# A fused attention, S5 and MLP kernel: S5 and MLP outputs computed in token order, gates read as rows, start and end written out anew

## The chip, the cores and the metric

The kernel runs on one core of a Trainium2 chip. The metric is the device time of one execution in microseconds; the median of three runs of the kernel before is 281.63 us (281.59 to 282.11). The engines that the text speaks of are TensorE (PE in the rows; PEld is its weight load), VectorE (DVE), ScalarE (ACT), GpSimd (POOL) and SyncE (SP), which here only issues DMAs.

## The reference

For each of 8 batches, x is 256 tokens by 256 features. A graph attention layer comes first, then a conditioned S5 (state space) and MLP layer. Cut to what matters:

```
# layer 0: attention over the first 20 tokens as keys, 16 heads, d = 0 and 1
self_feat = [x, q] @ W_self.T + b_self
for d in 0, 1:
    aff = (query . key) / 4, masked where the labels are empty, + label bias
    output += softmax(aff) @ kv, through Wout[d] + bout[d]
y = x + relu(self_feat + output)
# layer 1, with shift/scale/gate vectors from the condition t, per batch and feature
u  = _ln(y) * (1 + scale_a) + shift_a
s5 = 2 * Re(scan(u @ B_bar) @ C) + D_diag * u            # scan along the tokens
y2 = y + gate_a * s5
m  = (_ln(y2) * (1 + scale_f) + shift_f) through the second conditioning
out = y2 + gate_f * (gelu(m @ W1 + b1) @ W2 + b2)
```

The products that need precision are split: an operand is rounded to a high part (`_h`) and a low part (`_l`), and three products (high by high, low by high, high by low) are added, in `three`.

## The kernel before

Each engine has its own program, written out in order by hand; semaphores tie them together. A batch passes through three phases: A (features, queries, scores, softmax, attention; it ends with `residual`, which writes y), B (the first normalisation, S5, the second normalisation) and C (MLP). In a *turn*, phase A of batch u+2, phase B of u+1 and phase C of u are interleaved; a turn's arguments are `(un, ua, ub, uc)`, un being the batch whose inputs are loaded. A prologue does phase A of batches 0 and 1 and phase B of batch 0 together with the preparation of the weights. Six turns follow (`turn`, L1067 for TensorE), then `turn_bc` (B of batch 7, C of 6) and `turn_c` (C of 7). Batch u's MLP therefore begins at `mlp_up(u, 0)`, and the first turn's is `mlp_up(0, 0)`.

An engine executes strictly in the order of its program, so an instruction that waits holds all behind it. What decides the places around the change is:

- **MLP output.** `mlp_down` (L1042) puts out features on partitions and tokens along the row (weights stationary). ScalarE's `mlp_output` (L725) applies the gate and bias, which are then one scalar per partition. TensorE's `mlp_transposes` (L1059) turn the result into token order, and `result` (L1359) on VectorE adds y2. `mlp_transposes` stand last in a turn, ahead of `rowsums` and `features` of the next.
- **S5 output.** `s5_out` (L1007) also puts features on partitions. `skip_term` (L533, GpSimd) makes D·gate·u; `gated` (L1335, VectorE) combines both into aT; `s5_transposes` (L1015) turn it, and `s5_residual` adds y.
- **Bank FEAT.** `features(ua)` overwrites the bank that `residual(ua-1)` reads, so it waits for `y_ready` (L884).
- **Buffers.** `vo`, the attention's values, lies in the buffer of the normalised rows `ln` (L228). `normalize(0, 0)` so waits until all eight batches' values are stored to DRAM (L1309).
- **Weights.** w1 and w2 (1 MB each) are rounded by ScalarE whole (`high_part`), and their low parts are taken whole: w1's on VectorE, w2's on GpSimd.
- **SyncE** issues nearly all loads and stores. From batch 2 on, the keys' blocks (`key_blocks`, 8 DMAs) wait for the scores of the batch before; the value rows of batches 1 to 7 come in one set of 6 DMAs.

## Time and profile before

| | |
|---|---|
| median of 3 runs | 281.63 us |
| the profiled execution, its own time | 282.09 us |
| its span, first to last instruction | 280.2 us |
| mean granted TensorE clock | 0.967 |
| busy: PE, VectorE, ScalarE, GpSimd | 246.9, 200.8, 167.3, 103.3 us |
| mlp_up(0, 0) starts | 78.68 us |
| batch 7's attention products all issued | 241.06 us |

The span is 1.9 us shorter than the profiled execution's time. The trace's time 0 is its first instruction. In the lists of single instructions, a PE instruction's length is its latency; products issued back to back overlap, so what they cost is the distance from one start to the next. A granted clock of 1.00 is 2.4 GHz, 0.50 would be 1.2 GHz.

### The profile page before, as it was taken

The page shows a single profiled execution, that of the slowest core. Times are in us where ns is not written, and L with a number is a line of the kernel's source. Part 1 is how long each engine was busy: PE and PEld are TensorE (multiplying, and loading weights), DVE is VectorE, ACT ScalarE, POOL GpSimd, SP SyncE. Part 2 cuts the span into 40 slices and gives each one's busy share as a digit, 9 for nine tenths or more (in the row PEclk, how much of TensorE's full clock was granted, in tenths as well). Part 3 has the DMA queues.
Part 4 walks back from the last instruction along what each step waited for, and adds up shares of the span by engine and source line. Part 5 has one row for each costly group of instructions (what it writes and reads, how often), then busy time and mean ns, then how long its engine had stood idle before and what let it go on. Part 6 is the DMA issues. An engine that isn't in the chain of part 4 may idle for free.

```text
span 280.2 us, 5073 instructions
## 1 busy us (share of the span) xinstructions
PE 246.9 (88%) x1854; PEld 233.4 (83%) x1854; DVE 200.8 (72%) x427; ACT 167.3 (60%) x308; POOL 103.3 (37%) x175
## 2 busy tenths in 40 slices
PE   0889989364899999999999999999999999698894
PEld 0686979354789899999999999999899999697694
DVE  0568787579488958895989598958895798647430
ACT  2039454330488775877686678667865875472481
POOL 5745850623541264126313631463056305210100
PEclk9999997975999999999999999999999999979999
DMA  5995297493130006000500150015002000010001
GB/s 141 390 429 190 41 304 251 144 262 121 40 105 3 2 1 182 4 2 16 167 3 0 40 144 5 0 37 147 3 0 55 23 0 2 1 40 0 7 31 40
DMA packets 21403, 23.64 MB, mean 84 GB/s; under 512 B 12082, under 2 KB 16691, under 8 KB 20995
## 3 DMA queue, kind: packets, MB, share of 16 engines
q1 hardware_dynamic: 20416, 22.34, 25.9%
q10 hardware_dynamic: 962, 0.98, 1.2%
q8 instruction: 15, 0.25, 0.4%
q14 instruction: 10, 0.07, 0.1%
HBM read 18.30 MB, written 4.72 MB: 82 GB/s over the span
## 4 chain that ended last, share of the span: by engine, by line
PE 62%; DVE 19%; DMA 7%; SPq 6%; ACT 3%; issue 3%; ACTq 0%; POOL 0%; DVEq 0%
PE ps L858 13%; PE ps L859 11%; PE ps L860 11%; PE ps L982 6%; DMA vo<-ln 5%; PE ps L995 3%; PE ps L953 3%; PE ps L1004 2%; DMA stage<-in_wselfq 2%; SPq L368 2%; DVE bu L1320 2%; DVE bu L1330 2%; SPq L381 2%; DVE soft L1277 2%; DVE z L1325 2%
## 5 line engine op out<-in xcount | busy, mean ns | idle before, releaser
L501 POOL TENSOR_TENSOR soft<-soft,srec 128x640 f32<-128x640 f32 x16 | 20.4, 1278 | 67.2 <-DVE srec L1285 67.1
L858 PE MATMUL ps<-m_h,w_h 128*128 128x256 f32 x128 | 38.6, 302 | 2.7 <-DVE m_l L1352 2.7
L858 PE MATMUL ps<-gl_h,w_h 128*128 128x256 f32 x128 | 37.4, 292 | 1.8 <-DVE soft L1277 1.1
L860 PE MATMUL ps<-m_h,w_l 128*128 128x256 f32 x128 | 36.3, 283 | 0.0
L859 PE MATMUL ps<-m_l,w_h 128*128 128x256 f32 x128 | 36.2, 283 | 0.0
L860 PE MATMUL ps<-gl_h,w_l 128*128 128x256 f32 x128 | 36.2, 283 | 0.0
L859 PE MATMUL ps<-gl_l,w_h 128*128 128x256 f32 x128 | 36.2, 282 | 0.0
L720 ACT ACTIVATE late<-ps,small 128x256 f32<-128x256 f32 x64 | 26.7, 471 | 12.9 <-PE ps L860 12.9
L858 PEld LDWEIGHTS ps<-gl_h,w_h 128*128 128x128 f32 x128 | 24.4, 191 | 4.3 <-DVE soft L1277 3.1
L858 PEld LDWEIGHTS ps<-m_h,w_h 128*128 128x128 f32 x128 | 24.6, 192 | 3.3 <-issue 3.1
L1357 DVE TENSOR_TENSOR gl_l<-late,gl_h 128x512 fp32r<-128x512 f32 x32 | 21.4, 686 | 7.0 <-ACT gl_h L723 7.0
L859 PEld LDWEIGHTS ps<-m_l,w_h 128*128 128x128 f32 x128 | 24.6, 192 | 0.2
L860 PEld LDWEIGHTS ps<-m_h,w_l 128*128 128x128 f32 x128 | 24.6, 192 | 0.0
L859 PEld LDWEIGHTS ps<-gl_l,w_h 128*128 128x128 f32 x128 | 24.5, 191 | 0.0
L860 PEld LDWEIGHTS ps<-gl_h,w_l 128*128 128x128 f32 x128 | 24.4, 191 | 0.0
L687 ACT ACTIVATE pT<-ps 128x640 f32<-128x640 f32 x16 | 11.3, 704 | 21.4 <-PE ps L953 21.4
L940 PE MATMUL ps<-kbd,qT 128*128 128x160 f32 x128 | 23.4, 309 | 0.0
L982 PE MATMUL ps<-vbd,pT 128*128 128x112 f32 (+1 forms) x160 | 21.9, 288 | 1.2 <-ACT pT L687 1.2
L982 PEld LDWEIGHTS ps<-vbd,pT 128*128 128x128 f32 x160 | 20.6, 204 | 1.6 <-ACT pT L687 1.0
L723 ACT ACTIVATE gl_h<-late 128x512 fp32r<-128x512 f32 x32 | 20.2, 632 | 1.0
L940 PEld LDWEIGHTS ps<-kbd,qT 128*128 128x128 f32 x128 | 20.5, 198 | 0.0
L536 POOL TENSOR_TENSOR gdu<-uT,cur_a 128x512 f32<-128x512 f32 x8 | 9.1, 1138 | 28.9 <-ACT uT L695 28.9
(205 smaller groups left out, 703.8 us busy)
## 6 DMA issues: line engine op xcount, KB each, us to landing
adj<-in_adj SPq DMA_DIRECT2D x8, 440.0 KB, 3.4
vo<-ln SPq DMA_DIRECT2D x8, 320.0 KB
xT<-in_xT SPq DMA_DIRECT2D x8, 256.0 KB, 3.6
late<-in_wmod SPq DMA_DIRECT2D x1, 2048.0 KB, 11.1
x<-in_x SPq DMA_DIRECT2D x8, 256.0 KB, 4.0
stage<-in_w SPq DMA_DIRECT2D x2, 1024.0 KB, 6.4
out<-res SPq DMA_DIRECT2D x8, 256.0 KB, 3.7
vo_rows<-vo SPq DMA_DIRECT2D x4, 392.0 KB, 5.2
```

What stands on the lines that cost most here:

```text
L501: pool.tensor_tensor(soft[:, t], soft[:, t], srec[:, t].unsqueeze(2).broadcast_to([P, D * H, M]), ALU.mult).then_inc(probs_ready, 1)
L536: pool.tensor_tensor(gdu[:], uT[:], cur_a[:, 6:6 + KT].unsqueeze(2).broadcast_to([P, KT, N]), ALU.mult)\
L687: act.activation(pT[:, t], ps[:, PROB:PROB + 2].rearrange("p b n -> p (b n)")[:, 0:NC * P], ACT.Copy)\
L720: act.activation(gl[:, k], bank((PROB, B7)[q % 2], 2, N)[:, k % 2], ACT.Gelu_apprx_tanh, bias=b12[:, k:k + 1]).then_inc(gelu_s, 1)
L723: act.activation(gl_h[:, 2 * q:2 * q + 2], gl[:, 2 * q:2 * q + 2], ACT.Copy).then_inc(gl_hs, 1)
L858: pe.matmul(out, wh, xh, start=first, stop=False, skip_group_check=True)
L859: pe.matmul(out, wh, xl, start=False, stop=False, skip_group_check=True)
L860: return pe.matmul(out, wl, xh, start=False, stop=last, skip_group_check=True)
L940: last = pe.matmul(out[:, k * HB * M:(k + 1) * HB * M], qT[:, d, k, rows_t], kbd[:, u % 2, d, k].rearrange("p h m -> p (h m)"), start=Fals ...
L953: last = pe.transpose(ps[:, PROB + c // 4, c % 4 * P:(c % 4 + 1) * P], soft[:, t].rearrange("p h m -> p (h m)")[:, c * P:(c + 1) * P], ident)
L982: last = pe.matmul(out, pT[:, t, c * P:(c + 1) * P], values, start=False, stop=t == NT - 1 and c == NC - 1, skip_group_check=True)
L1357: dve.tensor_tensor(gl_l[:, two], gl[:, two], f32(gl_h[:, two]), ALU.subtract).then_inc(gl_ls, 1)
```

## The change

Nothing of what is computed changes; the layout of two outputs, the engine of some steps and the order of all five programs do.

- `mlp_down` takes the activations as stationary operand and w2 as moving one, so that its output has tokens on partitions. The gate is then a row along the features. `mlp_output` and `mlp_transposes` go; `gate_output` (VectorE) multiplies by the gate row.
- `s5_out` does the same, with C already multiplied by the gate row (`gated_weights`, GpSimd). The skip term enters by four transposes into the same accumulator (`s5_skip`), ahead of `s5_out`; `gated` and `s5_transposes` go.
- The gate rows of all batches are built once: three groups of columns, one transpose, a copy, a DMA to DRAM (`gates`), and a DMA of 384 KB per batch that repeats a batch's rows on all partitions (`load_gates`).
- `keep_y2` moves from ScalarE to GpSimd and adds the bias row there.
- `vo` has its own buffer; the wait at `normalize(0, 0)` goes. Each batch's values are stored and loaded in its own turn (`copies_of_values`, `value_rows`), 7 more DMAs a turn on SyncE.
- w1 and w2 are rounded in quarters, and `mlp_up(0, q)` and `mlp_down(0, q)` wait for one quarter each.
- The prologue, the first turn, the sixth turn and the end are written out, each in an order of its own; the four turns between follow a new `turn`. In it, `mlp_up(uc, 1)` and `(uc, 2)` precede the queries, `mlp_up(uc, 3)` precedes both scores, and `label_float` moves behind the last `transposed`.

```diff
+        vo = sb("label_values", [GR, B // GB, D * F])
-        vo = ln[0:GR, :].rearrange("p n t f -> p n (t f)")
...
+            def gated_weights(u):
+                waited(pool, c_ready, u)
+                pool.wait_ge(grow_loaded[u % 3], 16 * (u // 3 + 1))
...
+                pool.tensor_tensor(cwg[:], cw[:], grow[:, u % 3, 0], ALU.mult).then_inc(cwg_ready, 1)
+            def keep_y2(u):
+                pool.wait_ge(y2_ready, u + 1)
+                pool.wait_ge(res_ready, GIVEN + u)
+                pool.wait_ge(grow_loaded[u % 3], 16 * (u // 3 + 1))
+                pool.tensor_tensor(y2_kept[:], y2[:], grow[:, u % 3, 2].unsqueeze(1).broadcast_to([P, NT, F]),
+                                   ALU.add).then_inc(kept_s, 1)
...
             def turn(un, ua, ub, uc):
-                take_mlp_params(ub)
+                label_weights(ua)
+                gated_weights(ub)
                 take_s5_params(ub)
-                label_weights(ua)
-                take_gate(uc)
                 rstd_of(ub, 0)
                 skip_term(ub)
+                x_parts(un)
+                keep_y2(uc)
                 probabilities(ua, 0)
                 value_blocks(ua)
                 probabilities(ua, 1)
                 rstd_of(ub, 1)
-                if un is not None:
-                    x_parts(un)
+                take_mlp_params(ub)
...
+            def s5_skip(u):
+                pe.wait_ge(gdu_ready, u + 1)
+                pe.wait_ge(bu_turned, 3 * (u + 1))
                 for t in range(NT):
                     for k in range(KT):
+                        pe.matmul(bank(B6, NT, F)[:, t, k * P:(k + 1) * P], gdu[:, k, t * P:(t + 1) * P], ident,
+                                  start=t == 0 and k == 0, stop=False, is_transpose=True, skip_group_check=True)
+            def s5_out(u):
+                pe.wait_ge(cwg_ready, u + 1)
+                pe.wait_ge(cz_s, u + 1)
+                for t in range(NT):
+                    last = pe.matmul(bank(B6, NT, F)[:, t], cz[:, t * P:(t + 1) * P], cwg[:], start=False,
+                                     stop=t == NT - 1, skip_group_check=True)
...
+                for t in range(NT):
+                    rows_t = slice(t * P, (t + 1) * P)
                     for k in (2 * q, 2 * q + 1):
-                        last = three(ps[:, SCORE + f, 0:N], w2_h[:, k, cols], w2_l[:, k, cols], gl_h[:, k],
-                                     gl_l[:, k], k == 0, k == FT - 1)
+                        last = three(ps[:, SCORE + t, 0:F], gl_h[:, k, rows_t], gl_l[:, k, rows_t], w2_h[:, k],
+                                     w2_l[:, k], k == 0, k == FT - 1)
...
             def normalize(u, n):
-                if u == 0 and n == 0:
-                    dve.wait_ge(vo_stored, 16 * B)
...
+            def gate_output(u):
+                dve.wait_ge(kept_s, u + 1)
+                for t in range(NT):
+                    dve.wait_ge(ff_ready, NT * u + t + 1)
+                    dve.tensor_tensor(ffg[:, t], ps[:, SCORE + t, 0:F], grow[:, u % 3, 1], ALU.mult)
...
                 sums(ua, 0)
-                gated(ub)
+                label_counts(un)
+                s5_residual(ub)
                 sums(ua, 1)
-                s5_residual(ub)
                 statistics(ub, 1)
                 aggregate(ub, 1)
+                gate_output(uc)
                 normalize(ub, 1)
+                result(uc)
                 residual(ua)
...
                 mlp_low(ub)
-                result(uc)
```

**TensorE, where one middle turn ends and the next begins.** Before (L982 are the attention's products, L995 the second normalisation's transposes, L1063 `mlp_transposes`, L875 the first two products of `rowsums`, behind which two more and `features` follow):

```order
L995 MATMUL ps<-const,ln 128x128 x4
L982 MATMUL ps<-vbd,pT 128x112 x2
L982 MATMUL ps<-vbd,pT 128x2x64
L982 MATMUL ps<-vbd,pT 128x112 x2
L1063 MATMUL ps<-const,late 128x128 x4
L875 MATMUL ps<-x_h,ones_r 128x256
L875 MATMUL ps<-x_l,ones_r 128x256
```

and in the changed kernel, whose numbers for the same are L1100, L1087 and L973:

```order
L1100 MATMUL ps<-const,ln 128x128 x4
L1087 MATMUL ps<-vbd,pT 128x112 x2
L1087 MATMUL ps<-vbd,pT 128x2x64
L1087 MATMUL ps<-vbd,pT 128x112 x2
L973 MATMUL ps<-x_h,ones_r 128x256
L973 MATMUL ps<-x_l,ones_r 128x256
```

The four transposes between the last attention product and `rowsums` are gone.

**VectorE, from the shift of the scores to the second normalisation of a middle turn.** Before (L1275/L1277 `shift`, L1283/L1285 `sums`, L1340 `gated`, L1346 `s5_residual`, L1298/L1304 statistics):

```order
L1275 TENSOR_REDUCE smax<-ps 128x32
L1277 TENSOR_TENSOR soft<-ps,smax 128x640
L1357 TENSOR_TENSOR gl_l<-late,gl_h 128x512
L1283 TENSOR_REDUCE ssum<-soft 128x32
L1285 RECIPROCAL srec<-ssum 128x32
L1340 SCALAR_TENSOR_TENSOR late<-ps,cur_a,gdu 128x256 x2
L1283 TENSOR_REDUCE ssum<-soft 128x32
L1285 RECIPROCAL srec<-ssum 128x32
L1346 TENSOR_TENSOR late<-ps,y 128x512
L1298 BN_STATS st<-late 128x6 x2
L1304 BN_AGGR mv<-st 128x2 x2
L1312 TENSOR_SCALAR ln<-late,mv,rstd 128x256 x2
```

and in the changed kernel (L1394 `label_counts`, L1482 `s5_residual`, L1499 `gate_output`):

```order
L1421 TENSOR_REDUCE smax<-ps 128x32
L1423 TENSOR_TENSOR soft<-ps,smax 128x640
L1493 TENSOR_TENSOR gl_l<-late,gl_h 128x512
L1429 TENSOR_REDUCE ssum<-soft 128x32
L1431 RECIPROCAL srec<-ssum 128x32
L1394 TENSOR_REDUCE count<-adj 128x80
L1482 TENSOR_TENSOR late<-ps,y 128x512
L1429 TENSOR_REDUCE ssum<-soft 128x32
L1431 RECIPROCAL srec<-ssum 128x32
L1444 BN_STATS st<-late 128x6 x2
L1450 BN_AGGR mv<-st 128x2 x2
L1499 TENSOR_TENSOR late<-ps,grow 128x256 x2
```

`gated` is gone from between the two sums, `label_counts` and `s5_residual` stand there instead, and `gate_output` precedes the normalisation.

**ScalarE in the prologue, around the rounding of w1.** Before (L662 `features_high(1)`, L781 `high_part("w1")`, L687 the copies of the transposed probabilities of batch 0, L667 `features_full(1)`):

```order
L662 ACTIVATE sf_h<-ps 128x512
L781 ACTIVATE w_h<-stage 128x2048
L687 ACTIVATE pT<-ps 128x640 x2
L667 ACTIVATE sf<-ps 128x512
L679 ACTIVATE addT<-ps 128x256
```

and in the changed kernel (L814 the quarters of w1, L723, L728, L748 the other three):

```order
L814 ACTIVATE w_h<-stage 128x2x256
L723 ACTIVATE sf_h<-ps 128x512
L814 ACTIVATE w_h<-stage 128x2x256
L728 ACTIVATE sf<-ps 128x512
L814 ACTIVATE w_h<-stage 128x2x256 x2
L748 ACTIVATE pT<-ps 128x640 x2
```

The first quarter now stands ahead of `features_high(1)`, and all four stand ahead of the copies.

## Rows read from the trace of the kernel before

**Rows 1.** Busy time by stretch: length, engines, clock, DMA share, GB/s.

```profile
51.50:78.68 27.18, 16.27 (x90) 14.46 (x91) 17.31 (x32) 7.65 (x13) 12.60 (x13) 0.81 0.51 128
78.68:104.07 25.39, 24.87 (x200) 24.17 (x201) 20.21 (x44) 19.90 (x38) 9.96 (x12) 1.00 0.11 30
104.07:131.50 27.43, 27.10 (x220) 26.29 (x219) 22.28 (x48) 19.87 (x38) 10.48 (x13) 1.00 0.18 48
213.80:241.06 27.26, 26.93 (x219) 26.13 (x218) 22.28 (x48) 18.45 (x35) 9.10 (x12) 1.00 0.07 21
241.06:264.16 23.10, 18.50 (x127) 16.56 (x125) 14.38 (x34) 11.10 (x24) 3.59 (x9) 0.93 0.04 12
```

**Rows 2.** The list of instructions at a turn's end: start, length, engine, line.

```profile
158.76 0.60 PE L1063 MATMUL ps<-const,late 128*128 128x128 f32 x4
...
158.96 0.69 DVE L1291 SCALAR_TENSOR_TENSOR y<-ps,x 128x512 f32<-128x512 f32 x1 [1.95 <-PE ps L982]
...
159.70 0.39 PE L858 MATMUL ps<-x_h,wself_h 128*128 128x256 f32 x1
```

**Rows 3.** The same list, TensorE within a turn, around two waits.

```profile
136.73 0.28 PE L860 MATMUL ps<-m_h,w_l 128*128 128x256 f32 x1
137.12 0.36 PE L858 MATMUL ps<-sf_h,wq_h 128*128 128x256 f32 x1
...
147.06 1.03 PE L1012 MATMUL ps<-late,cw 128*128 128x256 f32 x4
148.31 0.38 PE L858 MATMUL ps<-gl_h,w_h 128*128 128x256 f32 x1 [0.22 <-DVE soft L1277]
...
155.57 0.71 PE L953 MATMUL ps<-const,soft 128*128 128x128 f32 x5
```

**Rows 4.** The same list, VectorE in that turn.

```profile
133.40 1.06 DVE L1248 TENSOR_REDUCE count<-adj 128x80 f32<-128x880 int32 x1
...
146.58 0.82 DVE L1275 TENSOR_REDUCE smax<-ps 128x32 f32<-128x640 f32 x1
...
151.47 0.78 DVE L1340 SCALAR_TENSOR_TENSOR late<-ps,cur_a,gdu 128x256 f32<-128x256 f32 x2
...
153.01 0.35 DVE L1285 RECIPROCAL srec<-ssum 128x32 f32<-128x32 f32 x1
```

**Rows 5.** Groups by line and form: count, busy, mean ns, idle before.

```profile
L501 POOL TENSOR_TENSOR soft<-soft,srec 128x640 f32<-128x640 f32 x16 | 20.4, 1278 | 67.2 <-DVE srec L1285 67.1
...
L470 POOL TENSOR_TENSOR x_l<-xT,x_h 128x512 fp32r<-128x512 f32 x6 | 7.7, 1290 | 6.9 <-ACT x_h L651 6.9
```

**Rows 6.** The list of instructions in the prologue.

```profile
39.75 1.91 ACT L781 ACTIVATE w_h<-stage 128x2048 fp32r<-128x2048 f32 x1 [0.84 <-DMA stage<-in_w]
...
52.21 4.50 POOL L614 TENSOR_TENSOR w_l<-stage,w_h 128x2048 fp32r<-128x2048 f32 x1
54.17 3.01 DVE L1312 TENSOR_SCALAR ln<-y,mv,rstd 128x256 f32<-128x256 f32 x2 [3.11 <-DMA vo<-ln]
...
57.00 1.05 PE L995 MATMUL ps<-const,ln 128*128 128x128 f32 x4 [3.92 <-DVE ln L1312]
```

**Rows 7.** Line L1312: count, shortest, median and longest in ns.

```profile
L1312 DVE TENSOR_SCALAR ln<-y,mv,rstd x16: 402/407/2690, 54.2 to 244.6; 128x256 f32<-128x256 f32 x16
```

**Rows 8.** The chain that ended last: start, length, what.

```profile
66.77 2.05 PE ps L1012 x4
...
92.21 0.86 PE ps L1012 x4
...
264.40 0.12 PE ps L858
```

**Rows 9.** The list of instructions at the kernel's end.

```profile
243.81 0.35 PE L858 MATMUL ps<-m_h,w_h 128*128 128x256 f32 x1 [2.15 <-DVE m_l L1352]
...
255.33 0.88 DVE L1340 SCALAR_TENSOR_TENSOR late<-ps,cur_a,gdu 128x256 f32<-128x256 f32 x2 [0.62 <-PE ps L1012]
...
276.95 0.69 DVE L1362 TENSOR_TENSOR res<-ps,y_kept 128x512 f32<-128x512 f32 x1 [4.62 <-PE ps L1063]
```

More of the change, by code:

```diff
@@ L333, in stepper, with all_turns @@
             return step
[L335 to L340 removed]
+        def all_turns(turn):
+            for i in range(1, B - 3):
                 turn(i + 3, i + 2, i + 1, i)
[L342 to L344 removed]
         @block.sync
@@ new lines, in _ @@
+            condition_part(2)
+            mlp_up(0, 0)
+            queries(2, 0)
+            ln_transposes(1, 0)
+            mlp_up(0, 1)
+            s5_in(1)
+            queries(2, 1)
+            additive(2)
+            mlp_up(0, 2)
+            scores(2, 0)
+            mlp_up(0, 3)
+            s5_skip(1)
+            scores(2, 1)
+            s5_out(1)
+            mlp_down(0, 0, 2)
+            prob_transposes(2, 0)
+            mlp_down(0, 1, 2)
+            own_features(2)
+            mlp_down(0, 2, 2)
@@ new lines, in _ @@
+            attend(2, 0)
+            prob_transposes(2, 1)
+            mlp_down(0, 3, 2)
+            ln_transposes(1, 1)
+            attend(2, 1)
+            all_turns(turn)
+            rowsums(7)
+            features(7)
+            mlp_up(5, 0)
+            condition_part(7)
+            mlp_up(5, 1)
+            ln_transposes(6, 0)
+            mlp_up(5, 2)
+            additive(7)
+            s5_in(6)
+            queries(7, 0)
+            queries(7, 1)
+            mlp_up(5, 3)
+            scores(7, 0)
@@ new lines, in _ @@
+            s5_skip(6)
+            s5_out(6)
+            scores(7, 1)
+            mlp_down(5, 0, 7)
+            mlp_down(5, 1, 7)
+            mlp_down(5, 2, 7)
+            ln_transposes(6, 1)
+            mlp_down(5, 3, 7)
+            prob_transposes(7, 0)
+            own_features(7)
+            prob_transposes(7, 1)
+            attend(7, 0)
+            attend(7, 1)
+            mlp_up(6, 0)
+            mlp_up(6, 1)
+            ln_transposes(7, 0)
+            mlp_up(6, 2)
+            s5_in(7)
@@ L1234, in _ @@
+            mlp_up(6, 3)
+            mlp_down(6, 0, None)
+            s5_skip(7)
+            s5_out(7)
+            mlp_down(6, 1, None)
+            mlp_down(6, 2, None)
+            ln_transposes(7, 1)
+            mlp_down(6, 3, None)
+            mlp_up(7, 0)
+            mlp_up(7, 1)
+            mlp_up(7, 2)
+            mlp_up(7, 3)
+            mlp_down(7, 0, None)
+            mlp_down(7, 1, None)
+            mlp_down(7, 2, None)
+            mlp_down(7, 3, None)
         @block.vector
```

588 lines of the change are left out of this document (348 added, 240 removed).

## The prediction

> **What bounds the kernel now.** I began with the busy time by stretch [rows 1]. In a middle turn (104.07 to 131.50, 27.43 us) the matmuls are busy for 27.10 us at a granted clock of 1.00, against 22.28 us of VectorE and 10.48 of GpSimd: the turns hang on TensorE. Five such turns end at 241.06, one every 27.4 us. The prologue's last stretch (51.50 to 78.68) is another matter: TensorE is busy for 16.27 of 27.18 us, at a mean clock of 0.81, and the end of the kernel from 241.06 has gaps too. So I went on with three lists of single instructions: a turn's end [rows 2], waits within a turn [rows 3, 4], and the prologue and the end [rows 6 to 9]. A change of layout that takes work from TensorE pays in a turn only as far as TensorE has something to do in its place; in the prologue and at the end what pays is a shorter chain.
>
> **The four transposes at a turn's end.** The attention products are all issued by 158.76, where `mlp_transposes` start; the last of them, complete a little later, releases `residual` at 158.96. It ran 0.69 us to 159.65, and `features`, which overwrite its bank, started 0.05 us later, at 159.70 [rows 2]. They started on y, not on TensorE. The 0.94 us from 158.76 to 159.70 hold four transposes and the four products of `rowsums`, at 0.12 us each [rows 8] 0.47 for either. Without them `features` still wait for y: TensorE will show a gap of some 0.45 us between `rowsums` and `features`, and this term is worth 0.
>
> **Within a middle turn.** A turn's time counts here from where the attention products of the turn before are all issued: 158.76 [rows 2], so 131.33 for the one shown. Two waits go. The queries started 0.39 us behind the last product of `mlp_up(uc, 1)`, where 0.12 is usual, so 0.27 us were spent waiting for the low part of the features [rows 3]; now `mlp_up(uc, 2)` and `s5_in` lie between. `mlp_down` started at 148.31, 1.25 us behind the start of an `s5_out` that takes 0.86 [rows 8], so 0.37 to 0.39 were spent waiting for VectorE's shift of the scores [rows 3]; now both scores, the skip transposes and `s5_out` (estimated 1.3 + 0.47 + 0.86 = 2.6 us) stand between the first scores and `mlp_down`, and a shift takes 1.6 (two instructions of 0.82). Together −0.64. One wait comes. VectorE needed 6.78 us from the start of the first shift (146.58) to the end of the second reciprocal (153.01 + 0.35). `gated` (two instructions, 0.78) leaves that stretch, and `label_counts` (1.06) and `s5_residual` (0.69, as `residual`, which is of its size [rows 2]) enter: +1.0 us [rows 4]. The scan's input comes two blocks earlier, but VectorE has `features_low` and `label_biases` before it; I put the gain at 0.7 us, so that it reaches the shift at 14.55 us of the turn, not at 146.58 − 131.33 = 15.25. So the second reciprocal ends at 22.35 of the turn (before: 153.36 − 131.33 = 22.03). GpSimd's multiplication takes 1.28 [rows 5], so the second set of transposed probabilities can start at 23.8. TensorE came to it at 155.57 − 131.33 = 24.24 [rows 3] and now comes 0.64 earlier, at 23.6; with small gaps that I did not follow up it may be 23.4. A wait of 0.2 to 0.4 us; I take 0.3. A middle turn is then 27.43 − 0.64 + 0.3 = 27.1 us, with ends at 26.5 (VectorE gets there in time and a further 0.3 of small gaps go) and 28.2 (VectorE 1.1 us later than I say). The skip transposes are as many as the S5 transposes that go, `s5_out` and `mlp_down` have as many products of as many columns as before: 0. ScalarE loses two instructions of `mlp_output` and one of `keep_y2`; it was not waited for, 0. GpSimd gains `keep_y2`, for which I take the 1.29 us of a multiplication of the same size (L470 [rows 5]), and half of that for `gated_weights`; at some 12.3 us of 27 this hides behind its waits. Four such turns: 108.4 us.
>
> **SyncE.** A turn's 7 further DMAs for values and one for the gate row stand between the keys' blocks and the next loads. None of what they bring is used before 20 us of the following turn, so I cost them at 0; this cover is gone if one round through DRAM takes over 15 us, of which no row of a turn says anything.
>
> **The prologue.** The early part gets later: wselfq is issued as the sixth DMA instead of the fourth, VectorE does a memset of 0.6 us ahead of the key mask, and `label_float(0)` stands behind the sine tables. I take 1.2 us at the first queries and 1.7 at the first scores. w1 arrives at 39.75 [rows 6]; all four quarters now precede the copies of the transposed probabilities, which before began at 41.57 behind the whole of w1 (1.91 us). I put them at 44, and y(0) at 49.6 instead of 47.9. Then it turns: `normalize(0, 0)` waited 3.11 us for the DMA of the values [rows 6], and its first half took 2.69 us where the median is 0.41 [rows 7], since GpSimd's 4.50 us for w2 were on. Both go: behind two quarters of w1 (0.69 each by the size [rows 2]), statistics and the GpSimd step it starts at 52.9, and its transposes at 53.7 instead of 57.00 [rows 6]. From there to `mlp_up(0, 0)` the old chain took 21.7 us. The new one loses `gated` and `s5_transposes` (1.5), and gains `label_counts(2)` (1.0) ahead of the scan and a wait of `features(2)` for y(1) behind the last attention product. Laid end to end at full clock, with the lengths that the same instructions have in the turns, it takes 18 us: to S5's input 1.4, S5 in 0.9, shift and `label_counts` beside it, scan 4.3, S5 out 0.9, shift, sums, `s5_residual`, statistics and normalisation of batch 0 in 6.0, attention of batch 1 and its residual 2.2, `features(2)` and condition 1.7, 0.6 for handing over. That would be 71.7. But this stretch ran at a mean clock of 0.81 [rows 1], and `s5_out` took 2.05 us in it instead of 0.86 [rows 8], after the engine had stood idle through VectorE's scan: the lower of its two levels, 1.2 against 2.4 GHz, with something on top. The new order has such gaps too (before S5 in, before the skip transposes), so I add 1.8: `mlp_up(0, 0)` at 73.5 instead of 78.68, with ends at 71.0 and 78.7 (nothing won, if the early delays and the w1 quarters come to 5 us).
>
> **First and sixth turn.** From `mlp_up(0, 0)` to the turn's end before: 25.39 us [rows 1]. The written-out order, laid end to end, needs 24.0 without a wait; I take 24.5. The quarters of w2 on GpSimd (1.15 each, a quarter of 4.50 [rows 6]) are done before `mlp_down(0, 0)`, some 14 us into it. The sixth turn was 27.26 [rows 1]; here the MLP input of batch 6 delays a copy of probabilities, and I take 27.2.
>
> **The end.** TensorE waited 2.15 us for the low part of batch 6's MLP input [rows 9]; in the new order its transposes precede the last `mlp_down` of the turn, and `mlp_up(6, 0)` follows the attention at once. The chain through S5 of batch 7 loses `gated` (0.88 [rows 9]) and the transposes. Laid end to end from the last attention product: residual to normalisation 3.8 (with the lengths of the turns, as all that follows), transposes and `mlp_up(6, 2)` to the end of `s5_in` 6.6, scan to 11.15, S5 out 12.0, second normalisation 16.0, MLP input 19.1, 96 MLP products 0.119 apart (0.12 [rows 8]) to 30.5, `gate_output` and `result` 31.85. Waits of 1.0, 1.25 and 1.15 remain in it, and such gaps held the clock at 0.93 [rows 1], so I add 1.0: 32.9. Before it was 276.95 + 0.69 − 241.06 = 36.6 [rows 9]. Ends: 31.5 and 36.
>
> **The sum.** 73.5 + 24.5 + 108.4 + 27.2 + 32.9 = 266.5, and 2.6 us for the last store as before (280.2 − 277.64): a span of 269.1. The profiled execution took 1.9 more than its span, 271.0, and the median of the runs was 0.46 below that execution: 270.5. I predict 270.5 us, 4% below 281.63.
>
> **A rule that speaks against part of it.** The one slow half of `normalize(0, 0)` [rows 7] shows a VectorE instruction held while GpSimd read two operands. The Trainium skill, SBUF — State Buffer, section "SBUF: two separate sides", goes further: a VectorE instruction with two operands in SBUF is held as well behind a GpSimd one that started first, for its whole length. In this trace the short and the long end of L1312 agree with the held fast instruction; for two operands no row read here decides.
>
> **Rivals.**
> 1. *VectorE held at the turn's end.* `label_weights` (GpSimd, 1.93 us) now starts as soon as `label_float` is done, some 0.9 us before the last attention product, and `result` and `mlp_low` now both read two operands from SBUF. If `result` is held, `residual` and `features` start up to 0.8 us later: 5 turns, +4, 274.5. For it: the 2.69 us [rows 7]. Against: by my order `result` starts 0.7 us ahead of it.
> 2. *The prologue wins nothing* (78.7): 275.7. For it: three early delays. Against: the 3.11 us wait was the last to end and is taken away at its root.
> 3. *All goes better*: the clock stays at 1.00 from 57 us on and VectorE is in time at the probabilities: −1.8, −1.0, −2.2 (four turns at 26.55): 265.5.
> 4. *Slower.* If any two-operand VectorE instruction is held behind a GpSimd one, the second reciprocal, behind which TensorE has little slack, slips. GpSimd is busy for 12.3 of 27 us, and some eight such instructions (scan, low parts, result) stand in a turn; each held by half a GpSimd instruction (0.65) in half the cases is 2.6 us on VectorE, which was busy for 22.28: turns of 29.6, 6 turns, +15: 285. It decides against the change from 11.1 / 6 = 1.9 us a turn on. Against it: 22.3 + 2.6 is still under 27.1.
> 5. *The change doesn't do what it says*: the new orders give back as waits what the layout takes off: 281.
>
> **Chances.** Forecast (266.5 to 274) 0.58; rival 1 0.10; rival 2 0.11; rival 3 0.14; rival 4 0.05; rival 5 0.02. The range 263 to 277 takes in rivals 1 to 3 with their own spread and leaves out 4 and 5 and a little at either side. Faster by over 0.2%, about what a measurement of this kernel can tell from no change: 0.92; within: 0.03; slower: 0.05.
>
> **What would show it.** A gap of 0.4 us between `rowsums` and `features` in every middle turn, ended by y; no wait of the queries or of the first `mlp_down`; a wait of 0.2 to 0.4 us at the second transposed probabilities, ended by GpSimd; middle turns of 27.1 us; `mlp_up(0, 0)` at 73.5; no DMA among what `normalize(0, 0)` waits for; 32.9 us from the last attention product to the end of the last result. The prediction is wrong if middle turns differ from 27.1 by over 0.7, or if `mlp_up(0, 0)` comes after 77.

## Result, and the profile after

The changed kernel took 280.29 us (median of 11 runs, 278.23 to 282.65) beside 281.71 us for the kernel before in the same series (280.94 to 282.99, 11 runs). The ratio is 0.9941, 95% interval 0.9913 to 0.9969: faster by 0.6%, where I had forecast 4% (270.5 us, range 263 to 277). The ratio is taken over the nine of the eleven runs that were in the chip's faster state (median 280.05). The profiled execution took 279.82 us, its span 277.4 instead of the 269.1 of my sum: 8.3 us to find.

The first view is again the busy time by stretch, now cut at the points of my sum: the start of y(0) at 50.30 (its end is 50.99), `mlp_up(0, 0)` at 76.92, the turns' ends at 105.04, 132.03, 158.98, 185.96, 212.91 and 243.00, and at `mlp_up(7, 0)`, 261.89. It answers to [rows 1].

```profile
core 0: us, PE busy (x) PEld busy (x) DVE busy (x) ACT busy (x) POOL busy (x), PEclk, DMA share, GB/s
50.30:76.92 26.62, 18.24 (x109) 15.08 (x108) 21.97 (x44) 12.97 (x26) 12.11 (x16) 0.87 0.45 132
76.92:105.04 28.12, 24.83 (x199) 23.81 (x197) 25.48 (x39) 17.25 (x31) 17.26 (x18) 1.00 0.15 36
105.04:132.03 26.99, 26.69 (x217) 26.09 (x216) 22.86 (x49) 18.39 (x35) 10.12 (x12) 1.00 0.34 91
185.96:212.91 26.95, 26.65 (x217) 26.07 (x216) 22.95 (x48) 18.37 (x35) 12.59 (x16) 1.00 0.27 76
212.91:243.00 30.09, 27.41 (x218) 26.02 (x216) 25.25 (x49) 16.68 (x33) 11.36 (x15) 1.00 0.14 41
243.00:261.89 18.89, 15.61 (x118) 14.25 (x117) 12.43 (x30) 9.67 (x19) 4.08 (x6) 1.00 0.00 1
261.89:277.40 15.51, 11.64 (x96) 11.44 (x96) 5.43 (x10) 5.64 (x13) 1.29 (x1) 0.98 0.10 34
```

The middle turns are as forecast: 26.99 and 26.95 us, TensorE busy for 26.7 of them, and the two between them 26.95 and 26.98. The others are not. The first turn takes 28.12 us, of which TensorE is busy for 24.83; there VectorE is busy for 25.48, against 22.86 in the middle turn that follows and has more instructions for it (49 against 39). The sixth takes 30.09 us with TensorE busy for 27.41 and VectorE for 25.25. So VectorE became slower in just the stretches that came out too long. Term by term, forecast to profile: `mlp_up(0, 0)` 73.5 to 76.92 (+3.4), first turn 24.5 to 28.1 (+3.6), four middle turns 108.4 to 107.9 (−0.5), sixth 27.2 to 30.1 (+2.9), the end 32.9 to 31.8 (−1.1), the store 2.6 as before. They add up to the 8.3.

Next, the groups of VectorE's instructions by line (busy us, mean ns of one, idle time before them). They answer to [rows 7]:

```profile
L1456 DVE TENSOR_SCALAR ln<-y,mv,rstd 128x256 f32<-128x256 f32 x16 | 10.1, 673 | 6.1 <-POOL rstd L534 6.1
L1456 DVE TENSOR_SCALAR ln<-late,mv,rstd 128x256 f32<-128x256 f32 x16 | 8.6, 578 | 4.3 <-POOL rstd L534 4.1
```

Before, the median half of [rows 7] took 407 ns, with one slow exception. Now both means, 673 and 578, are well above it: several instructions have grown, and a mean hides which. The list of single instructions shows them, here GpSimd's and VectorE's together in order of time (x2 are two halves in one row):

```profile
54.08 2.86 DVE L1456 TENSOR_SCALAR ln<-y,mv,rstd 128x256 f32<-128x256 f32 x2 [1.08 <-POOL rstd L534]
54.14 1.20 POOL L521 TENSOR_TENSOR vbd<-vo_rows,const 128x576 f32<-128x576 f32 x1
55.50 1.29 POOL L496 TENSOR_TENSOR x_l<-xT,x_h 128x512 fp32r<-128x512 f32 x1
82.85 2.99 POOL L639 TENSOR_TENSOR w_l<-stage,w_h 128x512 fp32r<-128x512 f32 x2
82.91 1.77 DVE L1493 TENSOR_TENSOR gl_l<-late,gl_h 128x512 fp32r<-128x512 f32 x1
100.24 3.44 DVE L1456 TENSOR_SCALAR ln<-late,mv,rstd 128x256 f32<-128x256 f32 x2
100.30 1.30 POOL L496 TENSOR_TENSOR x_l<-xT,x_h 128x512 fp32r<-128x512 f32 x1
101.55 1.97 POOL L503 TENSOR_TENSOR weighed<-weighed,lbias 128x880 f32<-128x880 f32 x1
217.09 1.81 DVE L1456 TENSOR_SCALAR ln<-y,mv,rstd 128x256 f32<-128x256 f32 x2 [1.08 <-POOL rstd L534]
217.15 1.28 POOL L566 TENSOR_TENSOR y_kept<-late,grow 128x512 f32<-128x512 f32 x1
```

Read them in pairs. `normalize(1, 1)` (L1456 at 100.24) takes 3.44 us where the same two halves take 0.73 elsewhere; beside it run GpSimd's `x_parts` (100.30 to 101.60) and, without a gap, `label_weights` (101.55 to 103.52). VectorE's end, 103.68, lies just behind the end of the second; the transposes that need the first half alone could start at 101.81, just behind the end of the first. The low part at 82.91 takes 1.77 us instead of 0.69, beside quarters of w2 that began 0.06 us ahead of it. `normalize(6, 0)` at 217.09 is lengthened by 1.08, beside the 1.28 us of `keep_y2`. Every held half of a normalisation, here and in the kernel before, ends 0.15 us behind the end of the GpSimd instruction beside it. In four of these halves (54.08, 55.41, 100.24, 217.09) VectorE's row nevertheless starts 0.06 to 0.09 us ahead of the long GpSimd row. What ran already was one of GpSimd's small copies of parameters (0.19 or 0.25 us), which alone lengthens nothing: in the middle turns the half beside it keeps 0.41. So the order of the recorded starts does not tell which of the two is held. Against the median of its own group the lengthenings of over 0.25 us add up to 13.5 us in the changed kernel (2.1 between y(0) and `mlp_up(0, 0)`, 6.7 in the first turn, 2.9 in the sixth up to the second normalisation, the rest in `mlp_low` of the middle turns and the end) and to 3.1 us before, 2.3 of it the one slow half of [rows 7].

What TensorE makes of it stands in its own list (idle time before an instruction and its releaser in brackets):

```profile
101.81 0.44 PE L1100 MATMUL ps<-const,ln 128*128 128x128 f32 x2 [0.72 <-DVE ln L1456]
103.73 0.44 PE L1100 MATMUL ps<-const,ln 128*128 128x128 f32 x2 [1.49 <-DVE ln L1456]
213.93 0.38 PE L950 MATMUL ps<-x_h,wself_h 128*128 128x256 f32 x1 [0.29 <-DVE y L1437]
221.73 0.44 PE L1021 MATMUL ps<-const,addn 128*128 128x128 f32 x2 [0.93 <-DVE addn L1413]
223.99 0.36 PE L950 MATMUL ps<-sf_h,wq_h 128*128 128x256 f32 x1 [0.96 <-issue]
```

Transposes of the normalised batch 1 wait 0.72 + 1.49 us at the end of the first turn. In the sixth the additive scores wait 0.93 us for VectorE, held at 220.61 behind `skip_term`, and the queries 0.96 us ("issue") for the low part of the features, which VectorE ended at 223.89 because the low part of the activations ahead of it took 1.69.

### The profile page after: what moved, and what is told of

It is laid out like the page before. It is cut to its first block and busy times, and to the rows that moved or that the text cites. A ratio compares the mean times of both kernels' runs of the same rounds, so it can differ in the third digit from the quotient of the medians.

```text
span 277.4 us, 5110 instructions
## 1 busy us (share of the span) xinstructions
PE 241.6 (87%) x1823; PEld 227.6 (82%) x1823; DVE 210.7 (76%) x430; ACT 155.8 (56%) x291; POOL 119.9 (43%) x186
## 5 line engine op out<-in xcount | busy, mean ns | idle before, releaser
L950 PE MATMUL ps<-w_h,gl_h 128*128 128x256 f32 x128 | 38.4, 300 | 0.3 <-DVE gl_l L1493 0.3
L781 ACT ACTIVATE late<-ps,small 128x256 f32<-128x256 f32 x64 | 26.6, 470 | 18.8 <-PE ps L952 18.7
L952 PE MATMUL ps<-w_h,gl_l 128*128 128x256 f32 x128 | 36.2, 283 | 0.0
L951 PE MATMUL ps<-w_l,gl_h 128*128 128x256 f32 x128 | 36.2, 283 | 0.0
L1493 DVE TENSOR_TENSOR gl_l<-late,gl_h 128x512 fp32r<-128x512 f32 x32 | 25.0, 784 | 10.0 <-ACT gl_h L784 10.0
L526 POOL TENSOR_TENSOR soft<-soft,srec 128x640 f32<-128x640 f32 x16 | 20.3, 1275 | 26.7 <-DVE srec L1431 26.5
L950 PEld LDWEIGHTS ps<-w_h,gl_h 128*128 128x128 f32 x128 | 24.4, 191 | 0.6 <-issue 0.5
L951 PEld LDWEIGHTS ps<-w_l,gl_h 128*128 128x128 f32 x128 | 24.5, 191 | 0.2
L952 PEld LDWEIGHTS ps<-w_h,gl_l 128*128 128x128 f32 x128 | 24.4, 191 | 0.0
L950 PE MATMUL ps<-sf_h,wq_h 128*128 128x256 f32 x64 | 20.5, 320 | 3.0 <-ACT sf L728 1.9
L744 ACT ACTIVATE soft<-soft 128x640 f32<-128x640 f32 x16 | 11.8, 738 | 18.5 <-DVE soft L1423 18.4
L748 ACT ACTIVATE pT<-ps 128x640 f32<-128x640 f32 x16 | 11.2, 703 | 18.7 <-PE ps L1058 18.6
L503 POOL TENSOR_TENSOR weighed<-weighed,lbias 128x880 f32<-128x880 f32 x8 | 15.4, 1925 | 13.6 <-ACT weighed L718 13.6
L1087 PE MATMUL ps<-vbd,pT 128*128 128x112 f32 (+1 forms) x160 | 20.1, 275 | 0.4 <-ACT pT L748 0.4
```

The source lines that it names most:

```text
L503: pool.tensor_tensor(weighed[:], weighed[:], wbias[:].unsqueeze(1).broadcast_to([P, NT * D * M, L]), ALU.mult).then_inc(label_weighed, 1)
L526: pool.tensor_tensor(soft[:, t], soft[:, t], srec[:, t].unsqueeze(2).broadcast_to([P, D * H, M]), ALU.mult).then_inc(probs_ready, 1)
L744: act.activation(soft[:, t], soft[:, t], ACT.Exp).then_inc(exped, 1)
L748: act.activation(pT[:, t], ps[:, PROB:PROB + 2].rearrange("p b n -> p (b n)")[:, 0:NC * P], ACT.Copy)\
L781: act.activation(gl[:, k], bank((PROB, B7)[q % 2], 2, N)[:, k % 2], ACT.Gelu_apprx_tanh, bias=b12[:, k:k + 1]).then_inc(gelu_s, 1)
L950: pe.matmul(out, wh, xh, start=first, stop=False, skip_group_check=True)
```

## Experiments

The theory, H: a VectorE instruction that reads two operands in SBUF, or a normalisation, waits for the GpSimd instruction beside it, and this accounts for most of the 8.3 us. Its rivals: the loss hangs on late transfers and on queue order in the prologue (D); the lengthened instructions fall in VectorE's slack and cost nothing (C); or GpSimd's own work, pushed later by waits, becomes what TensorE waits for (W).

**The holds taken away from three stretches.** GpSimd starts its long instructions only when the VectorE instruction concerned is through. There are nine such waits (one in the prologue, five up to the end of the first turn, three in the sixth turn); the text on record says seven.

```diff
             take_s5_params(0)
+            pool.wait_ge(ln_s[0], NT)
             value_blocks(1)
...
             gated_weights(1)
+            pool.wait_ge(ln_s[0], 2 * NT)
             low_quarter("w2", 0)
+            pool.wait_ge(add_ready, 6)
             skip_term(1)
+            pool.wait_ge(cz_s, 2)
             low_quarter("w2", 1)
...
+            pool.wait_ge(gl_ls, 3)
             keep_y2(0)
...
             take_mlp_params(1)
+            pool.wait_ge(ln_s[1], 2 * NT)
             x_parts(3)
...
             take_mlp_params(6)
+            pool.wait_ge(ln_s[0], 7 * NT)
             keep_y2(5)
+            pool.wait_ge(add_ready, 16)
             skip_term(6)
+            pool.wait_ge(gl_ls, 21)
             value_blocks(7)
```

> The changed kernel, in which GpSimd waits at seven places until a VectorE instruction with both operands in SBUF, or the normalisation, is through, before it starts its own two-operand instruction (prologue 1, first turn 4 with the one ahead of x_parts(3), sixth turn 3). Nothing is left out and nothing added. Theory H (VectorE instructions are held behind GpSimd's; in the changed kernel's profile 12.0 us of lengthened VectorE instructions lie in these three stretches, 2.1 + 6.7 + 3.2): mlp_up(0,0) at 74.9 instead of 76.9, first turn 25.2 instead of 28.1, sixth turn 28.1 instead of 30.1, together 7 us: 273.5. Rival D (the lost time hangs on late DMAs and on the order of the work, the holds fall in VectorE's slack): less than 1.5 us, 279 or more. Rival W (GpSimd's own work, pushed later by the waits, becomes the wait): the normalisations shorten to 0.73 us but the time is 280 or more.

Measured: 273.04 us (272.34 to 273.94), 0.9687 of the kernel before, interval 0.966 to 0.9715. The groups and the stretches of this kernel (y(0) to `mlp_up(0, 0)`; first turn; first middle turn; sixth turn, here up to the last y, 30.31 in the changed kernel):

```profile
L1465 DVE TENSOR_SCALAR ln<-y,mv,rstd 128x256 f32<-128x256 f32 x16 | 5.9, 410 | 6.2 <-POOL rstd L534 6.2
L1465 DVE TENSOR_SCALAR ln<-late,mv,rstd 128x256 f32<-128x256 f32 x16 | 5.9, 411 | 4.3 <-POOL rstd L534 4.2
```

```profile
51.10:75.58 24.48, 15.84 (x110) 13.30 (x109) 20.01 (x44) 12.98 (x26) 12.08 (x16) 1.00 0.52 148
75.58:100.26 24.68, 24.45 (x199) 23.85 (x197) 20.00 (x39) 17.35 (x32) 13.77 (x16) 1.00 0.09 19
100.26:127.83 27.57, 26.89 (x216) 26.07 (x215) 24.23 (x49) 18.33 (x35) 13.14 (x15) 1.00 0.40 105
208.83:236.53 27.70, 26.96 (x219) 26.33 (x218) 22.54 (x49) 16.81 (x33) 11.17 (x15) 1.00 0.14 44
```

All 32 halves of the normalisation are back at 410 ns. 3.4 us of lengthening are left elsewhere, 0.77 of them in the first turn (a low part of the activations beside a quarter of w2) and the others in `mlp_low`. The stretch from y(0) shortened from 26.62 to 24.48 us (as much as the 2.1 of the hold, but the clock was 1.00 here and 0.87 there, so not all of it need be the hold's), the first turn from 28.12 to 24.68, the sixth from 30.31 to 27.70. Waits were added and nothing removed, and the kernel became 7.2 us faster. Rivals C and W fall, and D falls as the account of these 7.2 us; what the prologue's queue orders cost beside them is measured below. The first middle turn gave 0.6 back (27.57 instead of 26.99): `x_parts(3)` and the label weights, now later, lie beside `mlp_low(1)`.

**One wait alone**, the one ahead of `x_parts(3)`.

> The changed kernel with one of the waits alone: GpSimd starts x_parts(3), and behind it the label weights, only when normalize(1, 1) is through, at the end of the first turn. Theory H with a critical place: 2.7 of the 6.7 us of lengthening in this turn go, and the two waits of the transposes for them, 0.72 + 1.49 = 2.2 us; the first turn is 25.9 instead of 28.1 us and the time 278.1. The four earlier lengthenings of the turn (4.0 us together) stay and are worth only the rest to the 24.7 of the run with all waits, 1.2 us, since VectorE has slack there. Rival S (every held microsecond on VectorE counts alike): 2.7 of the 3.44 in proportion 6.7, so 1.4 us, first turn 26.7. Rival N (the transposes wait for something else then): first turn 28.

Measured: 277.82 us (276.66 to 279.5), 0.9898 [0.9855, 0.9941]. First and sixth turn (the latter up to the last y):

```profile
77.50:103.01 25.51, 24.41 (x199) 23.82 (x197) 22.77 (x39) 17.30 (x31) 14.59 (x16) 1.00 0.10 21
211.47:241.79 30.32, 27.62 (x219) 26.25 (x218) 25.27 (x49) 16.70 (x33) 11.37 (x15) 1.00 0.12 41
```

The first turn is 25.51 us: this one hold of 2.7 us was worth 2.6, as much as the two waits of the transposes and a little more. The next turn gave 0.6 of it back, as in the run before (27.6 instead of 26.99, from y to y), so the net gain of this wait is 2.0 us. The four others of the turn, 4.0 us together, are worth 0.8 (25.51 − 24.68). The sixth turn, untouched, keeps its 30.3. By the medians the run is 2.5 us faster than the changed kernel; but the kernel before was faster in this series too (281.18), and by the two ratios the gain is 1.2 us with an uncertainty of about as much, so the number to go by is that of the stretches. A held microsecond costs what the next wait on TensorE makes of it, not what it lasts.

**ScalarE's order in the prologue.** In the changed kernel the first quarter of w1 waits for its data at the head of ScalarE's queue until 41.60, the features of batch 1 stand behind it, and TensorE's queries wait 1.90 us:

```profile
41.60 0.63 ACT L814 ACTIVATE w_h<-stage 128x512 fp32r<-128x512 f32 x1 [2.69 <-DMA stage<-in_w]
43.53 0.60 ACT L728 ACTIVATE sf<-ps 128x512 f32<-128x512 f32 x1 [0.30 <-DVE sf_l L1390]
44.27 0.36 PE L950 MATMUL ps<-sf_h,wq_h 128*128 128x256 f32 x1 [1.90 <-ACT sf L728]
```

```diff
-            high_quarter("w1", 0)
             features_high(1)
-            high_quarter("w1", 1)
             features_full(1)
-            high_quarter("w1", 2)
-            high_quarter("w1", 3)
             transposed(0, 0)
+            high_quarter("w1", 0)
             transposed(0, 1)
+            high_quarter("w1", 1)
             s5_weights()
...
             gate_rows_out()
+            high_quarter("w1", 2)
+            high_quarter("w1", 3)
             s5_input(0)
```

> The changed kernel with ScalarE's order in the prologue altered alone: the features of batch 1 and the transposed probabilities of batch 0 go ahead of the four quarters of w1, whose data landed only at 41.60 us. Theory Q (the quarters held ScalarE's queue, and with it the queries of batch 1, 1.90 us, at a lower clock behind it): y(0) at 47.5 instead of 50.3, and mlp_up(0,0) 2 to 2.8 us earlier: 278. Rival: VectorE is the bound from y(0) on (scan, shifts), or the w1 quarters come too late for mlp_up: under 0.7 us, 279.7.

Measured: 277.46 us (275.83 to 278.89), 0.9846 [0.9813, 0.9878]. ScalarE in this run:

```profile
42.70 0.60 ACT L728 ACTIVATE sf<-ps 128x512 f32<-128x512 f32 x1 [0.82 <-DVE sf_l L1390]
44.11 0.62 ACT L814 ACTIVATE w_h<-stage 128x512 fp32r<-128x512 f32 x1
```

The wait of the queries is gone. y(0) comes at 48.93 instead of 50.30 and `mlp_up(0, 0)` at 75.39 instead of 76.92. Half of the gain that I expected at y(0) is there. Five kernels whose program up to y(0) is that of the changed kernel (itself, and the runs with waits or with work added) start y(0) at 50.30 to 51.41, so 48.93 is clear of what it varies by. The median fell by 2.8 us, the profiled execution's span by 0.3 only. Where the profile lost it again can be read: its first turn takes 29.2 us instead of 28.1. The ten attention products behind the held normalisation, in the changed kernel and in this run:

```profile
104.00 1.27 PE L1087 MATMUL ps<-vbd,pT 128*128 128x112 f32 x10
```

```profile
102.67 2.32 PE L1087 MATMUL ps<-vbd,pT 128*128 128x112 f32 x10
```

In this run the granted clock is 0.50 from 101.8 to 105.2 us, behind the waits of 0.72 and 1.49 us for that normalisation; in the changed kernel it stays at 1.00 behind the same two waits. So a hold can cost 1.1 us more through the clock; what decides it is open. The gain of the order is between 1 and 3 us, its sign is sure.

**DMA order.** The text on record says that wselfq goes fourth; in the kernel that ran it goes second, behind `condT`, and the two small broadcasts and bout go behind it.

```diff
-            act.dma_start(small[:], dram["small"]).then_inc(s_small, 16)
             act.dma_start(condT[:], dram["condT"]).then_inc(s_cond, 16)
+            act.dma_start(wselfq[:], dram["wselfq"]).then_inc(s_wselfq, 16)
+            act.dma_start(rows[:], dram["rows"]).then_inc(s_rows, 16)
+            act.dma_start(small[:], dram["small"]).then_inc(s_small, 16)
             act.dma_start(lbias[:], ...
-            act.dma_start(rows[:], dram["rows"]).then_inc(s_rows, 16)
             act.dma_start(bout_rows[:], ...
-            act.dma_start(wselfq[:], dram["wselfq"]).then_inc(s_wselfq, 16)
```

> The changed kernel with ScalarE's six first DMAs in the order of the kernel before (wselfq fourth instead of sixth, small and bout behind it). Theory: the condition's product starts at 8.5 us instead of 10.3, the first row sums at 16 instead of 17.5, and half of it reaches mlp_up(0,0): 279.5. Rival: the early chain hangs on other loads (wk, wout, w1), 280.3, no change.

Measured: 278.25 us (276.11 to 280.47), 0.9888 [0.9844, 0.9931]. First the condition's product in the changed kernel, then this run's:

```profile
10.27 2.05 PE L1208 MATMUL ps<-stage,condT 128*128 128x256 f32 x4 [10.27 <-DMA stage<-in_wselfq]
```

```profile
4.14 2.05 PE L1208 MATMUL ps<-stage,condT 128*128 128x256 f32 x4 [4.14 <-DMA stage<-in_wselfq]
10.00 1.19 PE L1211 MATMUL ps<-rows,const 1*128 1x256 f32 x2 [3.81 <-DMA const<-in_const]
```

The product starts at 4.14 instead of 10.27 us, then the next load (const) is awaited until 10.00. What is left: the first row sums at 15.47 instead of 17.51, y(0) at 48.27 instead of 50.30, 2.0 us earlier and again below the 50.30 to 51.41 above; the median fell by as much. I had expected 0.8.

**All three edits together.**

> The three edits together (GpSimd kept apart, ScalarE's order, DMA order). If the three causes are separate, the gains add: 7 + 2.3 + 0.8 off 280.3, 270, about the time that was forecast for the change (270.5). If holds are not the cause: 277 or more.

Measured: 267.65 us (267.2 to 269.11), 0.9504 [0.9478, 0.9531]. The single gains over 280.29 are 7.25, 2.83 and 2.04, sum 12.1; together they give 12.6. The changed kernel was measured in another series than these four; taken as ratios to the kernel before in each series the gains are 2.5, 1.0 and 0.5%, sum 4.0, and together 4.4%, each good to about 0.4. Within that they add, as separate causes do; the third, by its ratio alone, is hardly clear of nothing, and rests on the 2.0 us at y(0). From y(0), then first turn, a middle turn, the sixth and the end:

```profile
46.24:71.45 25.21, 17.86 (x107) 15.85 (x107) 20.35 (x45) 13.85 (x27) 12.08 (x16) 0.86 0.52 145
71.45:96.15 24.70, 24.49 (x198) 23.85 (x197) 19.99 (x39) 17.37 (x32) 13.80 (x16) 1.00 0.10 22
123.72:150.72 27.00, 26.71 (x217) 26.11 (x216) 22.95 (x48) 18.40 (x35) 12.47 (x15) 1.00 0.33 87
204.72:232.43 27.71, 26.97 (x219) 26.34 (x218) 22.54 (x50) 16.81 (x33) 11.18 (x15) 1.00 0.14 44
232.43:266.50 34.07, 26.98 (x212) 25.42 (x211) 17.86 (x39) 15.33 (x32) 5.37 (x7) 0.98 0.05 16
```

This version beats both kernels: 4.5% under the change as made, 5% under the kernel before. A middle turn is 27.00 us with TensorE busy for 26.71. What is still to be had lies in the first of these stretches, where TensorE is busy for 17.86 of 25.21 us at a clock of 0.86.

**Which GpSimd instructions hold.**

The kernel that ran leaves out the subtraction of the high parts and the weights of the labels, so its output is not that of the reference; only its times count.

```diff
-                pool.tensor_tensor(x_l[:], xT[:], f32(x_h[:]), ALU.subtract).then_inc(x_low, 1)
+                pool.tensor_copy(x_l[:], xT[:]).then_inc(x_low, 1)
...
-                pool.tensor_tensor(weighed[:], weighed[:], wbias..., ALU.mult).then_inc(label_weighed, 1)
+                pool.tensor_scalar(weighed[:], weighed[:], 1.0, None, ALU.mult).then_inc(label_weighed, 1)
...
-                pool.tensor_tensor(quarter(name, part_l, q), quarter(name, whole, q), ..., ALU.subtract)
+                pool.tensor_copy(quarter(name, part_l, q), quarter(name, whole, q))
```

> The changed kernel with GpSimd's low parts of the tokens (all but batches 0 and 1) and of w2, and the label weights, made instructions of one operand and the same size (the subtraction of the high part and the weights of the labels are left out). Question: which GpSimd instructions hold VectorE. Theory 2 (two operands on GpSimd are needed): the normalisation at the end of the first turn takes 0.73 us instead of 3.44, low parts of the activations beside w2's quarters 0.69, the first turn 25 to 26 us, the time 276 to 277. Theory 1 (any GpSimd instruction that reads memory holds VectorE): the normalisation is still about twice the GpSimd instruction's length less overlap, over 2 us, and the time stays within 1.5 us of 280.3.

Measured: 276.16 us (274.04 to 277.78), 0.985 [0.9792, 0.9908], the first turn 25.2 us. The same normalisation, and GpSimd beside it:

```profile
96.93 1.73 DVE L1454 TENSOR_SCALAR ln<-late,mv,rstd 128x256 f32<-128x256 f32 x2
96.98 0.61 POOL L496 CAST x_l<-xT 128x512 fp32r<-128x512 f32 x1
97.56 2.45 POOL L503 TENSOR_SCALAR weighed<-weighed 128x880 f32<-128x880 f32 x1
```

```profile
L1454 DVE TENSOR_SCALAR ln<-late,mv,rstd x16: 404/409/1002, 69.9 to 253.4; 128x256 f32<-128x256 f32 x16
```

It takes 1.73 us: 1.0 over its usual 0.73, and it ends at 98.66, long before the 2.45 us instruction of one operand that started at 97.56. Neither theory was quite right. The first half takes 0.81 us and ends 0.15 behind the copy: a copy of one operand holds too. The second half, from 97.66 on with nothing but the long instruction beside it, takes 1.00 us, the longest of its group (the third number in the second view) and 0.59 over the median: that instruction holds as well, but not to its end. The time is the one that theory 2 gave, but 2.1 us of it are already there at `mlp_up(0, 0)` (74.80 instead of 76.92): 0.7 at y(0), 0.7 by the shorter hold of the second half of `normalize(0, 0)` (0.83 instead of 1.53), and a rest that I can't assign. What exactly a GpSimd instruction of one operand shuts out stays open; I made no further run on it.

**Holds added to the middle turns.** Two multiplications on GpSimd, in two places:

```diff
+                for k in range(2):
+                    pool.tensor_tensor(spare[:, k], const[:, C_VMASK:C_END],
+                                       const[:, C_REP:C_REP + C_END - C_VMASK], ALU.mult)
```

once behind `rstd_of(ub, 0)`, once behind `x_parts(un)`.

> The changed kernel with two additional GpSimd multiplications of 128x576 (1.2 us each, two operands, results unused) in each of the four middle turns, right behind the reciprocal roots, where VectorE normalises batch ub. Theory H: normalize(ub, 0) takes some 2.5 us or more instead of 0.73, and the transposes that follow it 0.5 us later wait: a turn of 28.5 instead of 27.0, +6 us in all, 286. Rival C (VectorE's slack of 4 us a turn covers it, as the forecast's fourth rival was argued against): within 0.5 us a turn, 280 to 282.

> The same two additional GpSimd multiplications in the same four turns, but behind x_parts, where VectorE works on the scores in PSUM. Theory H: VectorE's shifts keep their 0.82 us, since they have one operand in SBUF at most; a turn stays within 0.3 us of 27.0 and the time is 280 to 281.5. Rival (GpSimd's load as such slows VectorE or delays the probabilities): as long as the run with the same instructions at the normalisation.

Measured: 285.03 us (284.7 to 285.38), 1.0147 [1.0101, 1.0192], at the normalisation; 283.65 us (282.07 to 286.24), 1.0092 [1.0058, 1.0127], at the shift. The first, in a middle turn (GpSimd, VectorE, then TensorE's transposes):

```profile
166.42 2.84 POOL L583 TENSOR_TENSOR spare<-const 128x576 f32<-128x576 f32 x2
166.49 2.92 DVE L1460 TENSOR_SCALAR ln<-y,mv,rstd 128x256 f32<-128x256 f32 x2 [0.72 <-POOL rstd L535]
168.14 0.41 PE L1104 MATMUL ps<-const,ln 128*128 128x128 f32 x2 [0.26 <-DVE ln L1460]
169.47 0.44 PE L1104 MATMUL ps<-const,ln 128*128 128x128 f32 x2 [0.91 <-DVE ln L1460]
```

`normalize(ub, 0)` takes 2.92 us, the transposes wait 0.26 and 0.91, the turn is 28.39 us (133.72 to 162.11) instead of 26.95: 1.4 us a turn for 2.2 held. Rival C falls here too. The second:

```profile
178.19 2.82 POOL L585 TENSOR_TENSOR spare<-const 128x576 f32<-128x576 f32 x2
179.44 0.82 DVE L1427 TENSOR_TENSOR soft<-ps,smax 128x640 f32<-128x640 f32 x1
180.19 1.37 DVE L1497 TENSOR_TENSOR gl_l<-late,gl_h 128x512 fp32r<-128x512 f32 x1
186.72 0.76 PE L1062 MATMUL ps<-const,soft 128*128 128x128 f32 x5 [0.44 <-POOL soft L527]
```

The shift, whose operand lies in PSUM, keeps its 0.81 and 0.82 us beside the same two GpSimd instructions. But `gelu_low(uc, 3)`, with two operands in SBUF, is held by 0.68 behind the second of them, the sums move by as much, and the second transposed probabilities wait 0.44: a turn of 27.66. I had looked at the shift and not at the next instruction in VectorE's queue. So the same load costs 1.4 or 0.7 us a turn by its place, and neither place was free. The four turns make 2.7 us; the profiled span grew by 4.6, of which 0.7 lie ahead of `mlp_up(0, 0)` and 1.2 in the first turn, which this edit does not touch and where the attention products behind the held normalisation again ran at half the clock (0.50 from 104.6 on).

## Why the prediction was wrong

- **The four transposes at a turn's end** (0): right. TensorE's `features` start on y, behind a gap ended by `y L1437`, as forecast; it is 0.29 us where I had said 0.45.
- **Middle turn** (27.1): right, 26.97. The waits of the queries and of `mlp_down` [rows 3] are gone. The wait of 0.3 at the second transposed probabilities did not come; VectorE was in time, since in these turns its held instructions come to 0.55 us at most (`mlp_low`, 1.44 instead of 0.89).
- **The prologue's early part** (y(0) at 49.6, against 47.9 before, which is the end of y(0): 47.23 + 0.69): its end is 50.99, 1.4 later than forecast. This step failed too, in its size. With wselfq second in the queue y(0) comes 2.0 earlier, where I had put the whole delay at 1.7; its fourth place, that of the kernel before, was not run. And w1's quarters, ahead of the features of batch 1 in ScalarE's queue, made TensorE wait 1.90 us. I had counted the quarters against the copies of the probabilities only. With the other order y(0) comes 1.4 earlier.
- **From y(0) to `mlp_up(0, 0)`** (23.9, from the end of y(0)): 25.93. This is the other step of the prologue that failed. The wait for the DMA [rows 6] went, as forecast; the slow half of [rows 7] did not. I wrote "both go", since GpSimd's w2 no longer lay there; but `value_blocks(1)` and `x_parts(2)` now did (54.14 to 56.79), and the two halves took 2.86 us. Without the hold the stretch, counted in the same way, is 23.8, as forecast. My 23.9 has 1.8 us in it for a lower clock, however, and in that run the clock was 1.00 throughout, so part of the agreement is luck.
- **First turn** (24.5): 28.12. The step that failed is "needs 24.0 without a wait": I costed the w2 quarters, `keep_y2` and the label weights as hidden behind GpSimd's own waits, and the VectorE instructions beside them at the lengths they have in the turns. The quarters themselves took 1.29 us, where nothing was in their way, and up to 1.75, instead of my 1.15. With the holds gone the turn is 24.68, 0.2 from my figure.
- **Sixth turn** (27.2): 30.1, for the same reason; without the holds it is 2.6 shorter (27.70 against 30.31, both up to the last y), so 27.5.
- **The end** (32.9): 31.8. The gaps came (0.63, 1.25, 0.49, 0.25 and 0.67 us) but the clock was 1.00 up to 261.89, so the 1.0 us that I added for it was not needed. The last `result` ended at 274.79.
- **The signs of being wrong.** Middle turns more than 0.7 from 27.1, or `mlp_up(0, 0)` after 77: neither came (26.97 and 76.92), and the prediction was wrong all the same. Both looked at places other than the two written-out turns, in which 6.5 of the 8.3 us lie.

- **The rivals.** Rival 4 had the mechanism, at 0.65 us a hit and with a chance of 0.05; I placed it in the middle turns, where the lengthenings stay under 0.6 us, and dismissed it by adding VectorE's busy time to its holds (22.3 + 2.6 under 27.1). That argument is about throughput. The holds struck in the written-out turns, at instructions for which TensorE was waiting: the run with one wait shows 2.6 us for one place in its turn. Rival 1, `result` behind `label_weights`, did not occur; `result` keeps its 0.69. Rival 2 was nearer to the prologue's 76.9 with its 78.7 than I with 73.5, partly for its own reason (early delays, 1.4 us more than I had put in) and partly for another, the hold. Rival 5, at 281 and a chance of 0.02, is the one whose number came out (280.3): the new orders gave back as waits most of what the layout took off, though not by their order as such but by what it laid side by side.

The Trainium skill, SBUF — State Buffer, section "SBUF: two separate sides", which I weighed and then left out of the sum, says that a VectorE instruction with two operands in SBUF, or in a fast mode, is shut out by a GpSimd instruction that began first, for all of it. The trace agrees for two operands on GpSimd: the low part at 82.91 starts 0.06 us behind the quarter of w2 and takes 1.77 instead of 0.69. It does not agree for the instruction of one operand and 2.45 us in the run above, which held a half by 0.59 us and during which that half ended. Nor does "began first" fit the recorded starts of the four halves that lead the long GpSimd row by 0.06 to 0.09 us, unless the small copy ahead of it counts.

## What to carry to other kernels

When an edit moves work to GpSimd, list for each GpSimd instruction which VectorE instructions will run beside it, and price those with two SBUF operands (and SBUF-to-SBUF normalisations) at their own length plus what is left of GpSimd's, also when GpSimd's long instruction comes just behind a short one. Compare the longest with the median of every group on VectorE: a mean of 578 ns hid one pair of 3.44 us. Where such a pair lies just ahead of something that TensorE waits for, make GpSimd wait: that took 7.2 us off this kernel with no instruction removed.

## What the runs showed that I had not expected

- The hold works both ways: of the two quarters of w2 at 82.85 the first took 1.29 us, and the second, begun at 84.10 while VectorE's held low part ran until 84.69, took 1.75. Kept apart from VectorE, all four quarters take 1.28 to 1.30.
- VectorE instructions with one operand in PSUM were not lengthened by over 0.25 us in any profile: the shift at 0.81 to 0.83 us beside GpSimd in the run with added work, `residual` and `s5_residual` at 0.69 and 0.68.
- In the stretch from y(0) to `mlp_up(0, 0)` the granted clock was 0.87 in the changed kernel and 1.00 with the holds gone; `s5_in` took 2.05 us in the one and 1.10 in the other. The changed kernel's TensorE had waited 0.95 us for the held normalisation and 1.20 for ScalarE just before; without the holds the first of the two is absent. But in the version with all edits, where it is absent as well, the clock of the stretch was again 0.86, and it took 25.21 instead of 24.48 us. That version has another order of ScalarE in this stretch as well, so the 0.7 us between them may be the clock's or the order's; no run parts the two, and what sets the clock there is open.
